# Four dense experts scaled by ScalarE and summed by TensorE, and a layer norm handed on by tiles and halves

**Profiler page.** The page is one execution under the profiler, slowest core; times in us unless marked ns, Lnnn a source line. Parts: engine busy times, 40 slices in busy tenths (PEclk is TensorE's granted clock), DMA queues, the critical chain, the costliest instruction groups (busy, mean ns, idle before and its releaser), DMA issues. The chain is left out here.

```text
span 305.1 us, 4780 instructions; the slowest of 8 cores (302.0 to 305.1 us)
## 1 busy us (share of the span) xinstructions
PE 266.8 (87%) x1655; PEld 193.3 (63%) x1655; DVE 219.8 (72%) x621; ACT 119.4 (39%) x223; POOL 74.7 (24%) x95
## 2 busy tenths in 40 slices
PE   8778999998999989999999992999969998879940
PEld 3345898987764678888888952656545564445640
DVE  2888384999986998998989995768986562036550
ACT  1464064535324335272454512210126548715400
POOL 3332034635605800000000000095633001100220
PEclk9999999999999999999999996699999999999895
DMA  6894899200000000000000000087567000000001
GB/s 180 207 287 117 236 330 350 121 1 2 0 1 2 0 0 3 0 0 2 0 2 1 1 2 0 0 206 166 127 155 178 2 2 4 0 1 0 3 0 43
DMA packets 15695, 20.86 MB, mean 68 GB/s; under 512 B 3600, under 2 KB 9888, under 8 KB 15664
## 3 DMA queue, kind: packets, MB, share of 16 engines
q1 hardware_dynamic: 14880, 19.37, 22.8%
q10 hardware_dynamic: 784, 1.11, 1.6%
HBM read 13.86 MB, written 0.26 MB: 46 GB/s over the span
## 5 line engine op out<-in xcount | busy, mean ns | idle before, releaser
L89 PE MATMUL bank<-ballast 128*128 128x512 bf16 x219 | 53.0, 387 | 3.5 <-DVE own_la_latent_peak L1401 1.8
L89 PEld LDWEIGHTS bank<-ballast 128*128 128x128 bf16 x219 | 21.3, 101 | 26.6 <-issue 5.9
L1401 DVE TENSOR_REDUCE own_la_latent_peak<-bank 128x1 f32<-128x512 f32 (+3 forms) x44 | 26.8, 639 | 10.4 <-PE bank L1246 10.0
L887 PE MATMUL bank<-own_w_raw,own_ffn_product 128*128 128x128 f32 x256 | 33.7, 277 | 0.0
L887 PEld LDWEIGHTS bank<-own_w_raw,own_ffn_product 128*128 128x128 f32 x256 | 32.3, 191 | 1.7
L935 ACT ACTIVATE own_ffn_silu<-bank 128x512 f32<-128x512 f32 x32 | 18.9, 599 | 34.9 <-PE bank L858 34.9
L1360 ACT ACTIVATE own_la_prob<-bank 128x512 f32<-128x512 f32 (+1 forms) x44 | 23.0, 559 | 16.6 <-PE bank L1270 11.0
L858 PE MATMUL bank<-XT_high,own_w_high 128*128 128x512 f32 x64 | 28.3, 442 | 1.1 <-PEq L160 0.4
L1162 POOL TENSOR_TENSOR own_la_parts<-own_la_kr,own_la_parts 128x512 fp32r<-128x512 f32 x2 | 2.5, 1274 | 93.0 <-ACT own_la_parts L1373 93.0
L858 PE MATMUL bank<-XT_high,own_w_low 128*128 128x512 f32 x64 | 25.2, 394 | 0.0
L858 PE MATMUL bank<-XT_low,own_w_high 128*128 128x512 f32 x64 | 25.0, 391 | 0.0
(11 more groups left out here) (327 smaller groups left out, 561.6 us busy)
## 6 DMA issues: line engine op xcount, KB each, us to landing
own_w_raw<-in_ffn_w SPq DMA_DIRECT2D x8, 768.0 KB, 14.6
own_la_stack<-own_la_parts SPq DMA_DIRECT2D x20, 128.0 KB, 2.7
own_la_stack<-Z SPq DMA_DIRECT2D x20, 128.0 KB, 2.4
X<-in_x SPq DMA_DIRECT2D x8, 256.0 KB, 6.9
w_wk<-in_wk SPq DMA_DIRECT2D x1, 512.0 KB, 7.0
w_wqT<-in_wqT SPq DMA_DIRECT2D x1, 512.0 KB, 7.0
w_wv<-in_wv SPq DMA_DIRECT2D x1, 512.0 KB, 6.8
w_wo<-in_wo SPq DMA_DIRECT2D x1, 512.0 KB, 7.1
```

Of the source, the lines that this page charges most:

```text
L89: self.nc.tensor.matmul(bank[:, :], self.ballast[:, 0:P], self.ballast[:, :], start=True, stop=True)
L887: last = nc.tensor.matmul(o[:, of_tile], product[n % PRODUCTS][:, of_tile], down[:, e, c, :], start=(c == 0 and t == 0), stop=(c == FC - 1 ...
L1401: v.tensor_reduce(peak[:, heads[0]:heads[0] + n, t], bank[banks[j % len(banks)]][:, 0:n * nk].rearrange("p (h k) -> p h k", h=n), AX, ALU. ...
```

**Old kernel.**

| what | value |
|---|---|
| measured, median of 3 runs | 308.08 us (307.29 to 311.78) |
| the profiled execution's own time, its span | 306.65 us, 305.1 us |
| PE, DVE, ACT, POOL busy over the span | 87%, 72%, 39%, 24% |
| DVE adds an expert's tile (L984), 128x128 | 28 from `Z`, 344 ns each, and 4 from a bank, 341 ns each; first start 173.0, last 182.9 us |
| ACT silu (L935), 128x512, and 128x4 (L114) | 599 ns, and 0.20 us |
| ACT `XT_high` (L945), then DVE `XT_low` (L1022), 128x512 | 0.60 us at 188.18, 0.69 us at 188.81 |
| DVE from a bank into `XB` (L1530), 128x256 | 421 ns |
| DVE on the first projection (L1425) | starts 191.46 us |
| TensorE's granted clock | 1.00 in 170 to 182.5 us, 0.50 in 187 to 194 us, 0.60 in 194 to 196 us, 1.00 from 196 us |

**Reference program.**

```python
x = L0_attn_x
x = x + _L0_attn_ref(_layernorm(x), ...)
x = x + _L0_ffn_ref(_layernorm(x), ...)      # the dense experts: the change is at their end
x = x + _L1_attn_ref(_layernorm(x), ...)     # begins with the layer norm that the change hands on
x = x + _L1_ffn_ref(_layernorm(x), ...)

def _L0_ffn_ref(x, gate_W, W_gate, W_up, W_down):       # E = 8 experts, TOP_K = 2
    pi = _sinkhorn(-(xf @ gate_W.T))
    _, top_idx = jax.lax.top_k(pi, TOP_K)
    g = jnp.einsum('nd,efd->enf', xf, W_gate)
    u = jnp.einsum('nd,efd->enf', xf, W_up)
    y = jnp.einsum('enf,edf->end', jax.nn.silu(g) * u, W_down)
    for k in range(TOP_K):
        out = out + y[top_idx[:, k], n_ar] * pi[:, k:k + 1]
    return out.reshape(B, T, D)
```

**Modification.** ACT multiplies experts 3 to 6 by their column of `mix`, 16 operations of 128x128 with a scale per partition, into `Z` (expert 6 straight from its bank). PE sums these four with fp32 matmuls against the identity into bank 7. DVE still adds experts 0, 1, 2 and 7, now all behind the last product, and then the bank's sum in one 128x512 operation. The ballast goes behind PE's sum and is cut from 20 to 15 matmuls. The normalised tiles are handed to PE one by one, and the transposes go to two banks, so that `XT_high` and `XT_low` are made in two halves of 128x256.

```diff
@@ -813,7 +813,7 @@
     def weigh():
         for k, out in enumerate((mix, place)):
             c.link(v.tensor_tensor(out[:], first[k][:], e[:, :, k:k + 1].to_broadcast(shape), ALU.mult))
-        c.link(v.tensor_tensor(mix[:], mix[:], place[:], ALU.add))
+        return v.tensor_tensor(mix[:], mix[:], place[:], ALU.add)
 
     return prepare, pick, weigh
 
@@ -825,7 +825,7 @@
     ctx = ExitStack()
     sb = lambda k, shape, dt=F32: p.sb(f"{name}_{k}", shape, dt, ctx=ctx)
     STEPS, SILUS, PRODUCTS, LAG, TAKE_LATER = E0 * FC, 3, 5, 4, 8
-    GATE, UP, Y, TURN = (0, 1), (3, 4, 2), (5, 6), 0
+    GATE, UP, Y, TURN = (0, 1), (3, 4, 2), (5, 6), (0, 2)
     silu, product = [sb(f"silu{i}", [P, T]) for i in range(SILUS)], [sb(f"product{i}", [P, T]) for i in range(PRODUCTS)]
     y, xn = p.Z[:].rearrange("p (e t) d -> p e t d", e=E0), p.x4
     la, e = sb("la", [P, TT, E0]), sb("e", [P, TT, E0])
@@ -835,12 +835,12 @@
     parts = {"high": p.w1_high, "low": p.w1_low}
     of_gate, of_up = ({k: w[:, :, i, :] for k, w in parts.items()} for i in range(2))
     down = p.w1_raw[:, :, 2, :].rearrange("p e (c d) -> p e c d", c=FC)
-    S = {k: p.sem(f"{name}_{k}") for k in ("gated", "upped", "silued", "multiplied", "narrowed", "y_taken", "dve", "act",
+    S = {k: p.sem(f"{name}_{k}") for k in ("gated", "upped", "silued", "multiplied", "narrowed", "y_taken", "weighed", "scaled", "summed", "dve", "act",
                                         "var", "guess", "normed", "x_turned", "x_high", "framed", "mixed")}
     sums_at = {n: i for i, n in enumerate(plan.step_of)} if plan else {}
     absorb_at, log_at, total_at = (plan.absorb_at, plan.log_at, plan.total_at) if plan else ({}, {}, {})
     MIX_STEP = 27
-    MIXED_AT = {MIX_STEP + 3: (0, 1), MIX_STEP + 4: tuple(range(2, E0 - 1))}
+    BY_PE, SUM, HALF = tuple(range(3, E0 - 1)), 7, TT // 2
 
     with nc.Block() as block:
         @block.sync
@@ -911,11 +911,16 @@
                 totals(n, "down")
             for n in range(STEPS - LAG, STEPS):
                 narrow(n)
-            p.keep_running(bank[1], 20)
-            pe.wait_ge(S["normed"], 1)
+            for i, e in enumerate(BY_PE):
+                pe.wait_ge(S["scaled"], i + 1)
+                last = nc.tensor.matmul(bank[SUM][:, :], p.ident[:, :], y[:, e].rearrange("p t d -> p (t d)"), start=(i == 0), stop=(i == len(BY_PE) - 1))
+            last.then_inc(S["summed"], 1)
+            p.keep_running(bank[1], 15)
             for t in range(TT):
-                last = nc.tensor.transpose(bank[TURN][:, t * P:(t + 1) * P], xn[:, t, :], p.ident[:, :])
-            last.then_inc(S["x_turned"], 1)
+                pe.wait_ge(S["normed"], t + 1)
+                last = nc.tensor.transpose(bank[TURN[t // HALF]][:, t % HALF * P:(t % HALF + 1) * P], xn[:, t, :], p.ident[:, :])
+                if t % HALF == HALF - 1:
+                    last.then_inc(S["x_turned"], 1)
 
         @block.scalar
         def _(act):
@@ -927,6 +932,20 @@
             def take(e):
                 act.wait_ge(S["narrowed"], (e + 1) * FC)
                 a(y[:, e], bank[Y[e % len(Y)]][:, :].rearrange("p (t d) -> p t d", t=TT), ACT.Copy).then_inc(S["y_taken"], 1)
+
+            def scale(e):
+
+                of_expert = y[:, e]
+                if e == BY_PE[0]:
+                    act.wait_ge(S["weighed"], 1)
+                if e == E0 - 2:
+                    act.wait_ge(S["narrowed"], (e + 1) * FC)
+                    of_expert = bank[Y[e % len(Y)]][:, :].rearrange("p (t d) -> p t d", t=TT)
+                else:
+                    act.wait_ge(S["y_taken"], e + 1)
+                for t in range(TT):
+                    last = a(y[:, e, t, :], of_expert[:, t, :], ACT.Copy, scale=p.mix[:, t, e:e + 1])
+                last.then_inc(S["scaled"], 1)
 
             for n in range(STEPS):
                 act.wait_ge(S["gated"], n + 1)
@@ -938,11 +957,13 @@
                 if n in log_at:
                     plan.act_absorb(act, log_at[n])
                     act.preload_act_table_set("silu_and_others")
-            take(E0 - 2)
+            for e in BY_PE:
+                scale(e)
             act.preload_act_table_set("natural_log_exp_and_others")
             p.ln_guess(act, Chain(act, S["act"]), ln, S["var"], 1, S["guess"])
-            act.wait_ge(S["x_turned"], 1)
-            a(p.XT_parts["high"][:, :], bank[TURN][:, :], ACT.Copy).then_inc(S["x_high"], 1)
+            for half in range(2):
+                act.wait_ge(S["x_turned"], half + 1)
+                a(p.XT_parts["high"][:, half * HALF * P:(half + 1) * HALF * P], bank[TURN[half]][:, 0:HALF * P], ACT.Copy).then_inc(S["x_high"], 1)
 
         @block.gpsimd
         def _(pool):
@@ -1001,13 +1022,16 @@
                 if MIX_STEP <= n < MIX_STEP + TOP:
                     pick(n - MIX_STEP)
                 if n == MIX_STEP + TOP:
-                    weigh()
-                for i in MIXED_AT.get(n, ()):
-                    dve.wait_ge(S["y_taken"], i + 1)
-                    mix(i, y[:, i])
+                    weigh().then_inc(S["weighed"], 1)
+                    dve.wait_ge(S["weighed"], 1)
+            for i in range(BY_PE[0]):
+                dve.wait_ge(S["y_taken"], i + 1)
+                mix(i, y[:, i])
             dve.wait_ge(S["narrowed"], STEPS)
             mix(E0 - 1, bank[Y[(E0 - 1) % len(Y)]][:, :].rearrange("p (t d) -> p t d", t=TT))
             dve.wait_ge(S["mixed"], len(mixed))
+            dve.wait_ge(S["summed"], 1)
+            c.link(v.tensor_tensor(p.XB[:], p.XB[:], bank[SUM][:, :].rearrange("p (t d) -> p t d", t=TT), ALU.add))
             for t in range(TT):
                 last = v.bn_stats(ln["st"][:, t, :], p.XB[:, t, :])
             c.link(last)
@@ -1016,10 +1040,12 @@
             c.link(last)
             p.ln_root(c, ln, S["var"], S["guess"], 1)
             for t in range(TT):
-                last = v.tensor_scalar(xn[:, t, :], p.XB[:, t, :], ln["mv"][:, t, 0:1], ln["rstd"][:, t:t + 1], ALU.subtract, ALU.mult)
-            last.then_inc(S["normed"], 1)
-            dve.wait_ge(S["x_high"], 1)
-            v.tensor_tensor(p.XT_parts["low"][:, :], bank[TURN][:, :], p.XT_parts["high"][:, :].bitcast(F32), ALU.subtract)
+                v.tensor_scalar(xn[:, t, :], p.XB[:, t, :], ln["mv"][:, t, 0:1], ln["rstd"][:, t:t + 1], ALU.subtract, ALU.mult)\
+                    .then_inc(S["normed"], 1)
+            for half in range(2):
+                part = slice(half * HALF * P, (half + 1) * HALF * P)
+                dve.wait_ge(S["x_high"], half + 1)
+                v.tensor_tensor(p.XT_parts["low"][:, part], bank[TURN[half]][:, 0:HALF * P], p.XT_parts["high"][:, part].bitcast(F32), ALU.subtract)
     ctx.close()
     if plan:
         plan.ctx.close()
```

**Outcome.** Run time went down by 0.91%.

The kernel with the change takes 306.15 us in the median of 26 runs (304.16 to 311.52), the kernel before, run beside it, 310.34 us (306.58 to 312.93). The ratio is 0.9909, 95% interval 0.9879 to 0.9940, about 2.8 us (1.9 to 3.7 by the interval). Against the 308.08 us measured ahead, the ratio gives 305.3 us, where 304.0 us had been forecast.

What follows compares the result with a forecast made beforehand. DVE alone was taken to bound the end of the mixing; 308.1 minus 2.3 (projections starting earlier) minus 1.8 (clock staying up) gives 304.0 us, range 302.4 to 306.2; 305.8 with the clock still falling.

Steps and rivals of the forecast that it cites:

- PE's sum: In the mixing after the change: four fp32 matmuls of about 0.86 us each, from 178.1 to 181.5, set its end.
- The order of the engines along the chain: Between statistics and projections before the change: DVE, PE, ACT, DVE follow one another until the projections start at 189.80.
- Bound before: End of the mixing before the change: DVE alone sets it, 28 of 32 tile additions behind the last products, statistics at 183.27.
- The mixing: From the last products to the statistics: these start at 182.2 rather than 183.27, 1.05 us saved.
- ACT's small operations: ACT's 16 scalings of 128x128 in the mixing: some 0.3 us each, ending near 178.6.
- the strongest way to slower: In the mixing, ACT's small operations cost 0.6 us each; statistics start 1.6 us later, the kernel ends at 308.4 us.
- The handover: From normalisation to projections: transposing during normalisation saves about 0.9 of 1.11 us, halves some 0.4 more.
- The clock probably stays up: First projections: PE no longer idles 4.5 us, so the first group shrinks by about 1.8 us; chance 65%.
- Nothing later has slack that takes this back: After the first projections: everything follows from them, so no later part takes back the saving.

**Why the forecast gain was too large.**

**The main cause.** The change gains because the chain from the last narrowing (PE's last 40 matmuls of the experts) to the first projection of the attention is shorter by 1.58 us at equal clock, and because TensorE's clock falls less around that place, which nets about another 1 us on the mean core. With the change's ballast left out, so that the clock fell to 0.50 on all cores before the projections ended, the mean core was still 1.67 us faster than before on the same chip (301.70 against 303.37 us); with the ballast it was 2.63 us faster (300.74). The 0.96 us between them have a standard error of about 0.4; on another chip, with PE's idle time around the transposes filled altogether, the mean core was 1.48 us faster than without the ballast. The measured gain in the time was 2.8 us (ratio 0.9909, 0.9879 to 0.9940), where 4.1 were forecast.

**What failed.** The order of the engines along the chain was forecast rightly, and so was what ends the mixing. The largest miss is the term for the clock: 1.8 us were taken off as if the clock stayed up on every core, and it stayed up on 8 of 16; measured on the mean core it was 1.07 us. Next, PE's sum was sized too short, 1.05 us saved against 0.77 measured. Last, the forecast had nothing later take any of this back, and left out that the clock falls again in the attention, at 1.6 us for each core that it meets, and that the time is the slowest of eight cores.

**Bound before: right, but miscounted.** DVE alone set the end. The forecast put 28 of its 32 additions behind the last products; behind the last one there were 20 from `Z` and 4 from a bank, and now there are 12 and 4. The sum went by start times and was not touched by the count. (16 additions, 4.8 us from 174.5, end at 179.3 and not at 179.4; nothing rests on it.)

**The mixing: mechanism right, 1.05 us forecast, 0.77 measured.** PE's sum was expected to end the mixing, and did: DVE waited 2.38 us for it. It was sized at 0.86 us for each matmul, 3.44 in all. The records run from 177.52 to 181.12 us, and DVE starts at 181.23: 3.71 us to the start of DVE's addition. The 0.28 us missing in the forecast is nearly this 0.27. With the mixing alone changed, and not the handover, the statistics came at the same 8.89 us after the last narrowing's start, where it had been 9.66 before.

**ACT's small operations: right.** They were put at about 0.3 us each, and the strongest way to slower, 0.6 us each, did not happen. Twelve took 3.60 us together, and the four that read a bank 1.11 us. A single record lasts longer, 0.39 and 0.35 us, but one starts before the last has ended: the starts are 0.29 us apart, and 0.25 where a bank is read. ACT was done at 177.68 us, long before PE's fourth matmul. The Trainium skill, "VectorE: DVE Perf Modes", section on the TRN2 errata, gives 224 cycles and one for each element at 1.2 GHz for ScalarE from SBUF, 0.29 us for 128 elements as an estimate; in the trace the distance between two starts agrees with that, and the length of one record, 0.39 us, does not.

**The handover: 1.3 us forecast, 1.26 measured on a core whose transposes had run at half clock, but partly for another reason.** This is the step that transposes each tile as soon as it is normalised, and makes XT_high and XT_low by halves. At equal clock it is worth 0.81 us: with the tiles handed on one by one but XT_high and XT_low in one piece the first projection came 14.64 us after the last narrowing, against 14.97 without either part and 14.16 with both. So tiles give 0.33 us and halves 0.48. The other 0.45 are the clock's: four transposes took 1.11 us at 0.50 and 0.66 at 1.00. The forecast put 0.9 on transposing during the normalisation, as if the 1.11 us belonged to the transposes and not to the clock; the tiles' transposes still span 1.10 us, as DVE delivers a tile only every 0.26 us or so.

**"The clock probably stays up", 65%, worth 1.8 us: right where it happened, and it happened on half of the cores; 1.07 measured.** Where it stayed, the stretch from the first projection to the sum that ends the first group was 4.50 us, 1.79 less than the 6.29 of the slowest core before; the mean of the eight cores before was 6.08, so even with the clock up everywhere the mean core gains no more than 1.58 in this stretch. But it stayed on 8 of 16 cores in two profiled executions of the changed kernel. Between the last ballast and the first projection PE still has only 1.1 us of transposes to do, and the second idle stretch, 1.2 us between transposes and projections, was left out of the forecast. With both gaps filled the clock stayed on all 8 cores. On the mean of the 16 cores the stretch shrank by 1.07 us, from 6.08 to 5.00. The forecast gave 65% to the clock staying up and still took off the full 1.8 us; 65% of them would have been 1.17. That this comes near the measured 1.07 is luck, as the 65% were meant for the kernel and not for a share of its cores.

**"Nothing later has slack that takes this back": it left out a later fall of the clock.** PE idles 1.85 us in the attention, and there the clock fell on some cores, at 1.6 us each, before as after: on 2 of 8 cores before, on 8 of 16 with the whole change, on 7 of 16 with its ballast left out. The first two differ by 0.39 us on the mean core, which is within what chance gives with so few cores. In nine profiled executions, of seven kernels whose attention was left alone (72 cores), it fell there on 15 of the 26 cores whose first projections had run at 1.00, and on 18 of the other 46, a difference that chance can give too. Among those others the fall depended on how long the first projections had taken: on none of the 17 cores with 5.9 to 6.3 us, but on 16 of the 19 with 5.76 or 5.77. So the two falls are not independent, but that mending the first raises the chance of the second is not shown. That the gap is the cause is shown: with 8 matmuls on constant data in it, the stretch from the first peaks of the scores to the statistics behind the attention was 65.6 us on all 8 cores and never 67.4. Why the two hang together is not shown; it would fit a check on PE's activity that keeps its own time, and meets these gaps at a phase that the execution draws. The Trainium skill, "TensorE: Matmul & The Clock Gate", Part 1, says that the activity window runs free and is not reset by the kernel's start. That cores of one execution part at the same instructions, 4.50 us here and 5.40 there, agrees with it, and doesn't prove it.

**The sum.** Means over cores, saved by the change: chain 1.58, transposes' clock 0.34, first projections' clock 1.07, together 2.99 us; less 0.39 in the attention, 2.60. The mean core's span fell by 2.63 on one chip. That the two agree so closely is luck: the final stage, where the clock falls on 3 of 8 cores before and on 3 of 16 after, is left out, and the 0.39 are not clear of chance. Against the forecast the mixing brings 0.28 less and the clock in the first projections 0.7 less, and these two are 1.0 of the 1.3 us between 4.1 and 2.8. The other 0.3 may be the attention's; they are smaller than the measurement's own interval (1.9 to 3.7 us) and stay open.

**The slowest core: not forecast at all.** The clock's repair hardly showed in the time by itself: the kernel before with its ballast lengthened from 20 matmuls to 38 was 1.56 us shorter in the transposes and first projections, and 309.79 us against 310.10 in all (ratio 0.999, 0.993 to 1.005, which doesn't exclude a gain of 1.56 us). The time is the maximum of eight cores, and in each execution other cores have a fall of the clock: one in the attention (1.6 us), one in the final stage (18.85 or 20.5 us; the granted clock was 0.50 on the one kind of core and 1.00 on the other). And sometimes a core comes late to the experts. In six profiled executions a core began them 2 to 8 us later than most, and in five of these it was the slowest core; one of the five was the kernel before with the longer ballast. All of that lies outside what the change touches. How much of the 1 us that the ballast nets on the mean core reaches the time stays open: 0.9891 with it and 0.9926 without it, on one chip, have overlapping intervals.

**What to carry to other kernels.**

Move work to idle engines when the trace shows one engine alone behind the last step, and size the new chain by the start of the consumer and not by the producer's rate: the sum by PE cost 0.27 us more than its matmuls' rate here. Take the clock out of a duration before crediting a restructuring with it (four transposes: 1.11 us at 0.50, 0.66 at 1.00), and ask of every idle stretch of PE, also the short ones behind the one that is filled, on how many cores the clock falls. When the time is the maximum of eight cores, a saving that only some cores get need not reach the time: on one chip filling PE's idle time brought the mean core 1.48 us and the slowest nothing (four executions each). A stretch that hardly varies between cores shows in one execution what the time shows only after many; one in which the clock falls on some cores needs several executions too.

**What was not expected of the hardware.**

- A core's clock at the first projections tells its clock 30 us later: a fall in the attention on 16 of 19 cores with 5.76 or 5.77 us in the first projections, and on 0 of 17 with 5.9 to 6.3 us.
- Around an idle stretch of 1.85 us of PE in the attention, with a ballast of 8 matmuls behind it, the clock fell to 0.50 on 33 of 72 cores; with 8 matmuls more in it, on none of 8.
- A 128x512 copy of ACT took 0.60 us, and two halves of it 0.38 us each, 0.89 from the first one's start to the second's end with a wait for the last transposes between them. DVE's subtraction took 0.69 us in one piece and 0.42 for each half. So the halves cost more work, and the split still gained 0.48 us, since DVE's first half runs beside ACT's second and ACT starts before the last transposes.
